# The recurrence's pair loop: one order for both halves of the rows, half a pair apart, and term products between the state products

**Profile.** How to read it: one execution, slowest core, us unless ns; L and a number is a source line. 1 busy time by engine, 2 the same in 40 slices (tenths; PEclk the granted TensorE clock), 3 DMA queues, 4 the chain that set the end, 5 groups by cost and what they waited for, 6 DMA issues and landing times. The chain is left out here.

```text
span 4261.8 us, 69860 instructions
## 1 busy us (share of the span) xinstructions
PE 3772.3 (89%) x22244; PEld 2610.1 (61%) x22244; DVE 3103.4 (73%) x8550; ACT 2311.4 (54%) x7477; POOL 2100.2 (49%) x1867
## 2 busy tenths in 40 slices
PE   5999999999997689699959999999999999957698
PEld 2344444444443656466637888888888888847465
DVE  4778778778773501289959999999999999958210
ACT  1666666666665511277623666666666666623211
POOL 2212212212211522133349999999999999803322
PEclk7999999999998589799979999999999999977799
DMA  4323323323243524145452323332323232168142
GB/s 114 81 73 84 85 75 82 84 76 83 74 107 91 187 92 134 48 184 208 176 153 32 43 37 44 36 45 36 44 36 45 36 44 36 23 185 268 55 135 79
DMA packets 466732, 378.00 MB, mean 89 GB/s; under 512 B 298861, under 2 KB 424586, under 8 KB 460229
## 3 DMA queue, kind: packets, MB, share of 16 engines
q1 hardware_dynamic: 454084, 348.38, 33.4%
q0 software_dynamic: 12288, 25.28, 1.8%
HBM read 221.61 MB, written 159.58 MB: 89 GB/s over the span
## 5 line engine op out<-in xcount | busy, mean ns | idle before, releaser
L750 DVE TENSOR_REDUCE at_neg_max<-at_slot 128x1 f32<-128x512 f32 (+3 forms) x1216 | 745.4, 654 | 247.6 <-PE at_slot L542 244.7
L672 ACT ACTIVATE at_prob<-at_slot 128x512 f32<-128x512 f32 (+1 forms) x1216 | 631.4, 577 | 354.5 <-PE at_slot L562 353.5
L2218 PE MATMUL sc_ps_o<-sc_terms,sc_ident 128*128 128x256 f32 x2048 | 608.3, 381 | 2.0 <-DVE sc_o_buf L2004 2.0
L2198 PE MATMUL sc_added<-sc_outer,sc_ident 128*128 128x128 f32 x3072 | 543.0, 286 | 67.1 <-POOL sc_outer L1919 47.4
L390 POOL TENSOR_SCALAR_AFFINE_SELECT at_prob<-at_prob 128x512 f32<-128x512 f32 x256 | 163.2, 638 | 887.5 <-ACT at_prob L672 887.3
L2110 ACT ACTIVATE sc_seen<-sc_state 128x512 f32<-128x512 f32 x256 | 269.6, 1053 | 540.7 <-DVE sc_prod L2022 535.5
L2022 DVE TENSOR_TENSOR sc_prod<-sc_state,sc_three 128x384 f32<-128x384 f32 x1024 | 559.3, 546 | 3.7 <-POOL sc_from_v L1904 3.7
L2198 PEld LDWEIGHTS sc_added<-sc_outer,sc_ident 128*128 128x128 f32 x3072 | 442.0, 191 | 155.2 <-issue 74.5
L2035 DVE TENSOR_TENSOR sc_rank<-sc_u,sc_pack 128x128 f32<-128x128 f32 x2048 | 529.6, 279 | 0.4
L2207 PE MATMUL sc_added<-sc_rank,sc_ident 128*128 128x128 f32 x2048 | 449.9, 301 | 69.2 <-DVE sc_rank L2035 68.5
L1934 POOL TENSOR_TENSOR sc_terms<-sc_seen,sc_pack 128x1024 f32<-128x1024 f32 (+2 forms) x288 | 491.7, 1743 | 0.0
(11 more groups left out here) (309 smaller groups left out, 6840.8 us busy)
## 6 DMA issues: line engine op xcount, KB each, us to landing
packed<-pr_pack SPq DMA_DIRECT2D x16, 3072.0 KB
sc_pack<-packed SPq DMA_DIRECT2D x512, 96.0 KB, 3.7
parts<-at_parts SPq DMA_DIRECT2D x96, 256.0 KB
f_up_w<-in_ffn_wi SPq DMA_DIRECT2D x16, 1024.0 KB
f_down_w<-in_ffn_wo SPq DMA_DIRECT2D x16, 1024.0 KB
at_q_stack<-parts SPq DMA_DIRECT2D x32, 384.0 KB
at_k_stack<-parts SPq DMA_DIRECT2D x32, 384.0 KB
slots<-at_no_row SPq DMA_DIRECT2D x2, 4128.0 KB
```

Source lines behind the costliest of these rows:

```text
L672: act.activation(prob[:, first:first + n, q1 - tiles * P:q1], ps[:, 0:n * tiles * P].rearrange("p (n k) -> p n k", n=n), ACT.Exp)\
L750: dve.tensor_reduce(neg_max[:, chunk, qt, h:h + n], ps[:, 0:n * tiles * P].rearrange("p (n k) -> p n k", n=n), AX.X, ALU.max, negate=True) ...
L2198: pe.matmul(added[h][:, 0:HALF], ident[:], outer[m % 2][:, 2 * n + s, h * HALF:(h + 1) * HALF], start=(s == 0), stop=False)
L2218: last = pe.matmul(ps_o[m % 2][:], ident[:], by_column[:, n], start=first, stop=last_one)
```

**Old kernel.**

| what | value |
|---|---|
| median of 3 runs | 4228.82 us (4225.24 to 4230.47) |
| the profiled execution's own time | 4263.54 us |
| its span | 4261.8 us |
| PE, DVE, POOL, ACT busy, of the span | 89%, 73%, 49%, 54% |
| 3100 to 3300 us: PE, DVE, POOL, ACT busy | 188.72, 197.25, 189.88, 136.97 us |
| 3100 to 3300 us: granted clock of PE | 1.00 |

**Computes.**

```python
def step(S, xs):
    r_t, w_t, k_t, v_t, a_t, b_t = xs
    sa = jnp.einsum('bhij,bhj->bhi', S, a_t)
    S = S * jnp.exp(w_t)[:, :, None, :] + sa[..., None] * b_t[:, :, None, :] + v_t[..., None] * k_t[:, :, None, :]
    o_t = jnp.einsum('bhij,bhj->bhi', S, r_t)
    return (S, o_t)
_, o = jax.lax.scan(step, S0, xs)          # 1024 steps, one after the other
```

**Change tried.** It gives the two halves of the rows the same order of operations, half a pair apart, and changes on PE where the term products and the outer products stand. On DVE the order in a pair, with the operations of the pair before marked by ', was: rank1 h1', products h0, state h1', sums h0, products h1, rank0 h0, sums h1, rank1 h0, rank0 h1, state h0. It becomes: products h0, rank1 h1', sums h0, state h1', rank0 h0, products h1, rank1 h0, sums h1, state h0, rank0 h1. On PE it was: outers h1, decayed h0, rank h0, terms, decayed h1, rank h1, outers h0 of the next pair, terms. It becomes: decayed h0, terms, rank h0, outers h1, decayed h1, terms, rank h1, outers h0 of the next pair. The reciprocal of the normalisation moves from pair 2 to pair 1, and the sum of the dot products for the span ahead from pair 3 to pair 2 (counted from 0).

```diff
--- before.py
+++ after.py
@@ -1776,7 +1776,7 @@
         SUMMED = (1, 3)
         SUMMED_HALVES = (0, 1)
         AHEAD = READY + 2 + len(SUMMED_HALVES)
-        L1, A0, D1, R0, A1, K0, R1, L0, K1, D0 = range(1, OPS + 1)
+        A0, L1, R0, D1, K0, A1, L0, R1, D0, K1 = range(1, OPS + 1)
         BEHIND = 5
 
 
@@ -2018,24 +2018,24 @@
             def products(g, m, pair, h, up=1):
                 q = g * PAIRS + pair
                 old = state[:, (m * PAIRS + pair - 1) % RING, :].rearrange("p (i j) -> p i j", j=D)
-                dve.wait_ge(chain, CHAIN + 1 + (q * OPS + D1 if h else (q - 1) * OPS + D0))
+                dve.wait_ge(chain, CHAIN + 1 + max(0, q * OPS + D1 if h else (q - 1) * OPS + D0))
                 dve.tensor_tensor(prod[:, h].rearrange("p v (i j) -> p v i j", j=D),
                                   old[:, rows[h], :].unsqueeze(1).broadcast_to(three_halves),
                                   three[g % 2][:, pair, :, :].unsqueeze(2).broadcast_to(three_halves),
                                   ALU.mult).then_inc(chain, up)
 
-            def sums_of(g, m, pair, h):
+            def sums_of(g, m, pair, h, up=1):
                 dve.wait_ge(chain, CHAIN + 1 + (g * PAIRS + pair) * OPS + (A1 if h else A0))
                 dve.tensor_reduce(u[:, pair, :, rows[h]],
                                   prod[:, h, 0:2].rearrange("p s (i j) -> p s i j", j=D),
-                                  AX.X, ALU.add).then_inc(chain, 1)
-
-            def rank_one(g, m, pair, h, step):
+                                  AX.X, ALU.add).then_inc(chain, up)
+
+            def rank_one(g, m, pair, h, step, up=1):
                 dve.wait_ge(chain, CHAIN + 1 + (g * PAIRS + pair) * OPS + (R1 if h else R0))
                 dve.tensor_tensor(rank[:, step, part_of[h]].rearrange("p (i j) -> p i j", j=D),
                                   u[:, pair, step, rows[h]].unsqueeze(2).broadcast_to(half_square),
                                   vectors(m, step, FB)[:, pair, :].unsqueeze(1).broadcast_to(half_square),
-                                  ALU.mult).then_inc(chain, 1)
+                                  ALU.mult).then_inc(chain, up)
 
             def new_state(g, m, pair, h, up=1):
                 q = g * PAIRS + pair
@@ -2058,21 +2058,25 @@
                         dve.wait_ge(pre, 1 + g * AHEAD + READY)
                         dve.wait_ge(firsts_copied, 1 + g + 1)
                     if last:
+                        products(g, m, pair, 0)
                         rank_one(*last, 1, 1)
-                    if last:
-                        products(g, m, pair, 0)
+                        sums_of(g, m, pair, 0)
                         new_state(*last, 1)
                     else:
-                        products(g, m, pair, 0, D1)
-                    sums_of(g, m, pair, 0)
+                        products(g, m, pair, 0, L1)
+                        sums_of(g, m, pair, 0, D1 - L1)
+                    rank_one(g, m, pair, 0, 0)
                     products(g, m, pair, 1)
-                    rank_one(g, m, pair, 0, 0)
+                    rank_one(g, m, pair, 0, 1)
                     sums_of(g, m, pair, 1)
-                    rank_one(g, m, pair, 0, 1)
+                    if pair % 2 == 0:
+
+                        dve.wait_ge(copied, COPIED + g * COPIES + pair // 2 - 1)
+                    new_state(g, m, pair, 0)
                     rank_one(g, m, pair, 1, 0)
-                    if pair == 2 and g >= 4:
+                    if pair == 1 and g >= 4:
                         invert(g - 4)
-                    if pair == 3 and ahead:
+                    if pair == 2 and ahead:
                         sum_dots(*ahead)
                     if pair == PAIRS - 1:
                         dve.wait_ge(dots_made, 1 + g + 1)
@@ -2080,14 +2084,10 @@
                         dve.tensor_tensor(from_u[m % 4][:], u[:, :, 0, :],
                                           dots[m % 4][:, :, 1, 0:1].broadcast_to([P, PAIRS, D]), ALU.mult)\
                            .then_inc(from_u_made, 1)
-                    if pair % 2 == 0:
-
-                        dve.wait_ge(copied, COPIED + g * COPIES + pair // 2 - 1)
-                    new_state(g, m, pair, 0)
 
             spans(part)
             end = before(NSPANS, 0, 0, 0)
-            rank_one(*end, 1, 1)
+            rank_one(*end, 1, 1, L1)
             new_state(*end, 1, D1 - L1)
 
             dve.wait_ge(chain, CHAIN + 1 + NSPANS * PAIRS * OPS + D1)
@@ -2192,7 +2192,7 @@
                     pe.wait_ge(pre, 1 + g * AHEAD + READY + of_halves[n // (PAIRS // 2)])
 
                 q = g * PAIRS + n
-                pe.wait_ge(chain, CHAIN + 1 + (q * OPS + D1 if h else (q - 1) * OPS + D0))
+                pe.wait_ge(chain, CHAIN + 1 + max(0, q * OPS + D1 if h else (q - 1) * OPS + D0))
                 summed = n // (PAIRS // 2) in SUMMED_HALVES and n % (PAIRS // 2) in SUMMED
                 for s in range(1 if summed else 2):
                     pe.matmul(added[h][:, 0:HALF], ident[:],
@@ -2228,19 +2228,19 @@
             def part(*at):
                 ahead, behind = there(*at, 1), there(*at, -2)
                 for n in range(PAIRS):
-                    add_outers(*at, n, 1)
                     add_decayed(at[0], n, 0)
-                    add_rank(at[0], n, 0)
                     if behind:
                         add_terms(*behind, 2 * n)
+                    add_rank(at[0], n, 0)
+                    add_outers(*at, n, 1)
                     add_decayed(at[0], n, 1)
+                    if behind:
+                        add_terms(*behind, 2 * n + 1)
                     add_rank(at[0], n, 1)
                     if n + 1 < PAIRS:
                         add_outers(*at, n + 1, 0)
                     elif ahead:
                         add_outers(*ahead, 0, 0)
-                    if behind:
-                        add_terms(*behind, 2 * n + 1)
 
             spans(part)
             for g in range(NSPANS - 2, NSPANS):
```

**Effect.** Faster: a run takes 1.1% less time than it did.

The changed kernel takes 4181.73 us (median of 4 runs, 4179.34 to 4183.07) against 4229.65 us before (median of 4, 4225.24 to 4231.14). The ratio is 0.9888, with a 95% interval of 0.9871 to 0.9905: 48 us or 1.1% faster. The forecast was 4206 us, in a range of 4188 to 4226.

A forecast was written before the change was run, and what follows sets the result against it. The prediction took VectorE to bound the recurrence. From 4229 us it subtracted 15 for the wait once per span and 8 for further hidden waits, giving 4206 us, range 4188 to 4226.

The forecast's parts named there:

- VectorE is the limit, and GpSimd allows more: In the recurrence, VectorE is busy 197 of 200 us and sets the time; GpSimd, busy 190, allows the change.
- A pair costs 2.78 us when nothing waits: VectorE's ten operations per pair, unchanged in number, take 2 x 0.46 + 2 x 0.33 + 6 x 0.20 = 2.78 us.
- the case for 4290 us: TensorE's rank products 0.15 us late in eight fuller half pairs per span: 77 us lost; chance of slower 0.12.
- The wait once per span: State addition of half 1, behind two extra TensorE products: wait falls from 0.34 to about 0.1 us, 15 us gained.
- Further hidden waits: VectorE pairs of 2.82 to 2.88 us in the timeline, against 2.78, suggest more waits; 8 us credited.

**Why the prediction was right in direction and half in size.**

The main cause of the measured 48 us: VectorE, the limit of the recurrence, no longer waits for TensorE's rank product in front of its state additions. A span of 16 steps (8 pairs) shrank from 23.79 to 23.06 us, and 64 times 0.73 us are 47 us. Of this one wait per span, behind two extra products on TensorE, was 0.42 us; with only those two products moved in the old kernel it took 4203.8 us, 25.5 less than before. Some 0.26 us per span were small waits, most of them of 0.01 to 0.04 us, in front of and around the other state additions. That they too are waits for TensorE is read from their places; no run took them away by themselves.

- **VectorE is the limit, and GpSimd allows more.** Right. VectorE went from 197.25 to 200.00 us busy of 200, and with dots and reciprocal put back in the pairs where they were the kernel took 4181.9 us, no more than the full change. So GpSimd's earlier dots gave nothing.
- **A pair costs 2.78 us when nothing waits, from start-to-start distances.** Right: 2.77 us, in the five pairs of a span that have no further operation.
- **TensorE would come late by up to 0.15 us in the fuller half pairs (the case for 4290 us).** It didn't. Its rank product in the fullest half pair of a span ended 0.15 us before the state addition was to start, where a late addition had started 0.10 us after the product's end: it was in time by some 0.05 us. That it can fail is shown by the two orders taken one by one: TensorE's new order alone took 4337.0 us and VectorE's new order alone 4257.1 us, both slower than before.
- **The wait once per span: 0.34 us now, 0.1 us left, so 64 x 0.24 = 15 us.** This is the step that failed first, by its size. The 0.34 us was the idle time, which counts from the end of the record in front, 0.55 us long; but the next operation may start 0.46 us after that one's start. The distance was 0.89 us, so the wait cost 0.42 to 0.43 us. And nothing was left of it. The forecast gave no working for the 0.1 us, and of the room it named only the 0.08 us that TensorE has over in a fuller half pair. But the usual rank product ends 0.34 us before its state addition where 0.10 are enough, and VectorE has one more operation of 0.20 us just ahead of this half pair (from_u). By an estimate from these rows that is 0.08 + 0.24 + 0.20 = 0.52 us of room for the 0.44 us of the two extra products, and the trace shows some 0.05 us to spare. The term was 27 us, not 15.
- **Further hidden waits, 8 us credited.** Right mechanism, mis-sized, and this is the second half of the miss: the timeline had them open to sight in pairs of 2.82 and 2.88 us against 2.78. From start to start and summed over a span, VectorE's rank terms went from 6.48 to 6.33 us, its state additions from 3.25 to 3.17 and its products from 7.89 to 7.38, of which 0.42 are the large wait and 0.05 the reciprocal's place: right ahead of the products it shortens their distance from 0.46 to 0.41 us. The rest, with small changes elsewhere, is 0.26 us, and 0.26 x 64 are 17 us, not 8. The reciprocal's 0.05 us, some 3 us in all, stood in no term of the forecast. 27 + 17 + 3 are the 47 us that the spans show.

How the gain arises was only half seen as well. The two halves of the change lose time alone: with VectorE's order alone a span lost 4 x 0.25 us, since two outer products of half 1, waiting for a state addition, stood ahead of the decayed and rank products of half 0. Moving the outer products of both halves behind the rank and term products was worth 66 us (4257.1 to 4190.6 us), and moving the term products ahead of the rank products the last 9, which is the wait of 0.13 us after the two extra products. More than half of the gain, on the other hand, needed neither order: moving two products in the old kernel gave 25.5 of the 48 us.

On how to read TensorE here: its busy time rose from 188.72 to 196.89 of 200 us, which looks like a full engine, but start to start its work was 19.6 us of a span of 23.79 (56 small products and two extra ones at 0.22 us, 16 terms at 0.43). The Trainium skill, page "Perfetto Trace Analysis", in its opening note calls matmul busy time a bad metric for how close a kernel is to its limit, because matmuls are pipelined. This trace agrees: the term product's record is 0.60 us long although the next product may start after 0.43, so it hides the wait behind it where the next one starts only after 0.59 us.

**What to carry to other kernels.**

When an engine is the limit and never seems to wait, compare the start-to-start distances of each place in its loop with the smallest ones of the same operation: the excess is the wait, and idle time shows only what a long record in front doesn't cover (here 0.34 of 0.43 us, and next to nothing of the small ones). On an engine that works in program order, a product that itself has to wait belongs behind the products that the limiting engine waits for. The two engines' orders have to fit each other: here each of the two new orders alone made the kernel slower and both together made it faster. An idle time of an engine that only keeps up, like GpSimd's 33.4 us in front of the dots, is its spare time and says nothing of a gain; what it does say is how far the loop may shrink, here from 23.06 to 22.6 us a span.

**What the runs showed of the hardware that was not expected.**

VectorE's records grew longer without costing anything: in the mean over the page, the rank terms from 279 to 289 ns, the products from 546 to 553 and the sums from 416 to 426, while the distances between starts stayed at 0.20, 0.46 and 0.33 us. It doesn't go with the order of the operations: with the term products alone put back the rank terms took 278 ns, and with dots and reciprocal alone put back, at the pace of the full change, 310 ns. What sets the length is not known. The Trainium skill, page "VectorE: DVE Perf Modes", section "The DRAIN you can't avoid", says that the next operation doesn't start until the pipeline has emptied, and that a semaphore after each operation costs nothing extra. For the first this trace shows a start 0.46 us after that of an operation recorded as 0.57 us long, so a record's end is not where the next one may begin; when the pipeline is empty it doesn't show. The second no run here can show, since every operation of the loop waits on a count and raises it; ten of them fit into 2.77 us without a gap.

The products' distance to the next operation fell to 0.41 us where a reciprocal of 16 elements stood right ahead of them, in every kernel with VectorE's new order. In the kernel before, where it stood ahead of a state addition, that one's distance fell from 0.20 to 0.18 us. Why is not known; no run took it apart.
